# A TensorE loop of three turns over weight products and first-chunk rounds, 64x64 products in it, and a folded first output

## The diff under test

TensorE's program of the weight products and the first chunk's rounds becomes a loop of three turns with four places. In turn 0 each place runs six staged products and skips its round; in turns 1 and 2 it skips the products and runs a round. Waits take their counts from the turn, and three semaphores of free banks replace those of copies. All rounds use the 64x64 first tile. The first output sums the two rows of W0 that share a Gram entry, in 5 slots instead of 8; the Gram entries are read back by eight loads instead of one, and VectorE adds the two weight rows. The cube of the first chunk goes into `acc_ps` as before and that of the second into `t2_ps[0]`; it is copied and stored by itself, ahead of the first output.

```diff
-GRAM_SLOTS = 8
+GRAM_SLOTS = 5
-SQUARES = (1,)
+PARTS = (0, 6, 12, 18, STAGED)
...
+        cube_ps = [acc_ps, t2_ps[0]]
...
+                for side in range(2):
+                    load_gram(0, side, slice(0, 128), range(0, 2))
+                    load_gram(1, side, slice(0, 96), range(2, 4))
+                    load_gram(3, side, slice(96, 128), range(2, 4))
+                    load_gram(2, side, slice(0, 128), range(4, 5))
...
             def store_out(c):
+                cols = slice(c * CHUNK_B, (c + 1) * CHUNK_B)
+                sp.wait_ge(cube_copied, c + 1)
+                sp.dma_start(out[J:2 * J, cols], out_sb[:, 0, :]).then_inc(out_stored, 16)
                 sp.wait_ge(acc_copied, c + 1)
-                cols = slice(c * CHUNK_B, (c + 1) * CHUNK_B)
-                sp.dma_start(out[J:2 * J, cols], out_sb[:, 0, :]).then_inc(out_stored, 16)
                 sp.dma_start(out[0:J, cols], out_sb[:, 1, :]).then_inc(out_stored, 16)
...
+            def fold_rows():
+                dve.wait_ge(w_rows_loaded, 16)
+                dve.tensor_tensor(w_rows_sb[:, 0, :, :], w_rows_sb[:, 0, :, :], w_rows_sb[:, 1, :, :], ALU.add)\
+                    .then_inc(w_rows_folded, 1)
...
-                act.activation(out_sb[:, :, :].rearrange("p k b -> p (k b)"), acc_ps[:, :], ACT.Copy).then_inc(acc_copied, 1)
+                act.activation(out_sb[:, 0, :], cube_ps[c][:, 0:CHUNK_B], ACT.Copy).then_inc(cube_copied, 1)
                 act.wait_ge(acc_done, c + 1)
+                act.activation(out_sb[:, 1, :], acc_ps[:, CHUNK_B:], ACT.Copy).then_inc(acc_copied, 1)
...
+            def staged_part(part):
+                for i in range(PARTS[part], PARTS[part + 1]):
+                    if i < EXTRA_AT:
+                        near_product(i)
+                    elif i < FAR:
+                        extra_product(i - EXTRA_AT)
+                    elif i < ACROSS:
+                        far_product(i - FAR)
+                    else:
+                        across_product(i - ACROSS)
...
+            def first_tile(o, more):
+                r, rb = o % 2, o % RING
+                pe.wait_ge(xb_loaded[rb], 16 * GROUP_B * (o // RING + more + 1))
+                pe.wait_ge(z1_made, Z1_OPS * (o + RING * more + 1))
+                pe.wait_ge(t1_free, 2 * (o + RING * more) + 2)
+                pe.sem_inc(round_begun, 1)
...
             warm_up()
-            near_products()
-            extra_products()
-            far_products()
-            across_products()
-            for o in range(CHUNK_OCTS):
-                cubes(o)
+            pe.sem_inc(t1_free, T1_BANKS)
+            pe.sem_inc(t2_free, T2_BANKS)
+            pe.sem_inc(te_free, TE_BANKS)
+            with pe.Fori(0, 1 + CHUNK_OCTS // RING) as turn:
+                for k in range(RING):
+                    with pe.If(turn < 1):
+                        staged_part(k)
+                    with pe.Else():
+                        cubes(k, turn // 2)
             natural_products()
             output(0)
             for o in range(CHUNK_OCTS, OCTS):
-                cubes(o)
+                cubes(o, 0)
             output(1)
```

More of the change, by code:

```diff
@@ L44, with k30_kernel @@
 ROW_B = QUAD_B // 2
-SQUARES = (1,)
-def late_kernel(nc, x_dims, w0_turned, w0_rows, w1, out):
+PARTS = (0, 6, 12, 18, STAGED)
+def k30_kernel(nc, x_dims, w0_turned, w0_rows, w1, out):
     with ExitStack() as ctx:
@@ L64, in late_kernel @@
         te = sb("te", [P, FIELDS, SIDE_B])
-        gram = sb("gram", [P, 2, GRAM_SLOTS, SIDE_B])
+        gram = sb("gram", [P, 2, GRAM_SLOTS + 3, SIDE_B])
         v1 = sb("v1", [P, FIELDS, J])
@@ L78, in late_kernel @@
         te_slots = w0_sb[:, :, :].rearrange("p v h -> p (v h)").rearrange("p (c k b) -> p c k b", c=2, k=SLOTS_EACH)
-        w_rows_sb = sb("w_rows_sb", [P, GRAM_SLOTS, J])
+        w_rows_sb = sb("w_rows_sb", [P, 2, GRAM_SLOTS, J])
         w_cross = sb("w_cross", [P, FIELDS, FIELDS])
@@ L108, in late_kernel @@
         w_rows_loaded = sem("w_rows_loaded")
+        w_rows_folded = sem("w_rows_folded")
         x_loaded = [sem(f"x_loaded{n}") for n in range(X_PARTS)]
@@ L135, in late_kernel @@
         z2_made = sem("z2_made")
+        round_begun = sem("round_begun")
         t1_done = sem("t1_done")
@@ L138, in late_kernel @@
         te_done = sem("te_done")
-        t1_copied = sem("t1_copied")
-        t2_copied = sem("t2_copied")
-        te_copied = sem("te_copied")
+        t1_free = sem("t1_free")
+        t2_free = sem("t2_free")
+        te_free = sem("te_free")
         te_stored = sem("te_stored")
@@ L146, in late_kernel @@
         acc_done = sem("acc_done")
+        cube_done = sem("cube_done")
+        cube_copied = sem("cube_copied")
         acc_copied = sem("acc_copied")
@@ L154, in late_kernel @@
         CROSS_OPS = (1, 3, 5, 6)
-        NEAR_STORES, EXTRA_STORES = 8, 4
+        NEAR_STORES, EXTRA_STORES, GRAM_LOADS = 8, 4, 8
+        T1_BANKS, T2_BANKS, TE_BANKS = 4, 2, 1
         LATER = (CHUNK_OCTS, CHUNK_OCTS + 1)
@@ L263, in store_te @@
             def store_te(c):
-                sp.wait_ge(te_copied, CHUNK_OCTS * (c + 1))
+                sp.wait_ge(te_free, TE_BANKS + CHUNK_OCTS * (c + 1))
                 for side in range(2):
@@ L277, in store_te, with load_gram @@
                     .then_inc(te_slots_loaded, 16)
-                grams = bass.AP(d_te.tensor, d_te.offset,
-                                [[GRAM_SLOTS * SIDE_B, P], [S, 2], [1, GRAM_SLOTS * SIDE_B]])
-                sp.dma_start(gram[:, :, :, :].rearrange("p c k b -> p c (k b)"), grams).then_inc(gram_loaded, 16)
+                own = d_te[:, 0:FIELDS, :, :].rearrange("c (q m) h b -> q c m (h b)", q=BLOCKS)
+                def load_gram(q, side, rows, slots):
+                    width = len(slots) * SIDE_B
+                    source = own[q, side, :, q * EIGHT * SIDE_B:].rearrange("m (g n) -> m g n", n=width)
+                    target = gram[rows, side, slots.start:slots.stop, :].rearrange("p k b -> p (k b)")
+                    sp.dma_start(target, source).then_inc(gram_loaded, 16)
+                for side in range(2):
[3 more added lines that the diff above has]
+                    load_gram(2, side, slice(0, 128), range(4, 5))
             def store_out(c):
+                cols = slice(c * CHUNK_B, (c + 1) * CHUNK_B)
+                sp.wait_ge(cube_copied, c + 1)
+                sp.dma_start(out[J:2 * J, cols], out_sb[:, 0, :]).then_inc(out_stored, 16)
                 sp.wait_ge(acc_copied, c + 1)
-                cols = slice(c * CHUNK_B, (c + 1) * CHUNK_B)
-                sp.dma_start(out[J:2 * J, cols], out_sb[:, 0, :]).then_inc(out_stored, 16)
                 sp.dma_start(out[0:J, cols], out_sb[:, 1, :]).then_inc(out_stored, 16)
@@ L308, in _ @@
             load_extra()
-            sp.dma_start(w_rows_sb[:, :, :].rearrange("p k j -> p (k j)"), w0_rows).then_inc(w_rows_loaded, 16)
+            sp.dma_start(w_rows_sb[:, :, :, :].rearrange("p n k j -> p (n k j)"), w0_rows).then_inc(w_rows_loaded, 16)
             for n in range(2, X_PARTS):
@@ L460, in _ @@
             add_extra()
+            fold_rows()
             for o in range(CHUNK_OCTS, OCTS):
@@ L485, in copy_x @@
                 act.activation(xe[o % 2][:, :, 0:FIELDS], x[:, o * OCT:(o + 1) * OCT, :], ACT.Copy).then_inc(xe_copied, 1)
[L487 to L494, removed]
             def copy_t1_row(o, row):
@@ L499, in copy_t1_row @@
                 act.wait_ge(t1_done, 2 * o + 2)
+                if bank == 0:
+                    act.wait_ge(near_stored, 16 * NEAR_STORES)
                 target = t1[:, :, :].rearrange("p h (c b) -> p c h b", c=2)[:, :, :, at:at + ROW_B]
                 act.activation(target, t1_ps[bank % 4][:, :].rearrange("p (c b h) -> p c h b", c=2, h=FIELDS),
-                               ACT.Copy).then_inc(t1_copied, 1)
+                               ACT.Copy).then_inc(t1_free, 1)
             def copy_t2(o):
@@ L508, in copy_t2 @@
                 act.activation(target, t2_ps[o % 2][:, :].rearrange("p (c b s) -> p s c b", c=2, s=HALF), ACT.Copy)\
-                    .then_inc(t2_copied, 1)
+                    .then_inc(t2_free, 1)
             def copy_te(o):
@@ L516, in copy_te @@
                 act.activation(te[:, :, at:at + QUAD_B], te_ps[:, :].rearrange("p (b h) -> p h b", h=FIELDS),
-                               ACT.Copy).then_inc(te_copied, 1)
+                               ACT.Copy).then_inc(te_free, 1)
             def copy_acc(c):
+                if c == 0:
+                    act.wait_ge(acc_done, 1)
+                else:
+                    act.wait_ge(cube_done, c + 1)
+                    act.wait_ge(out_stored, 32 * c)
+                act.activation(out_sb[:, 0, :], cube_ps[c][:, 0:CHUNK_B], ACT.Copy).then_inc(cube_copied, 1)
                 act.wait_ge(acc_done, c + 1)
-                if c > 0:
-                    act.wait_ge(out_stored, 32 * c)
```

(98 more changed lines are left out.)

## The computation

```python
def _L0_rec_ref(inputs, W0, W1):       # inputs: 512 x 32 x 32 (batch, fields h, dims d)
    x = inputs
    res = []
    for W in (W0, W1):                 # W0: (32*32, 128), W1: (32*128, 128), float32
        prev = x.shape[1]
        z = jnp.einsum('bhd,bmd->bhmd', inputs, x).reshape(b, n * prev, k)
        x = jnp.einsum('bpd,pj->bjd', z, W)
        res.append(x)
    return jnp.sum(jnp.concatenate(res, axis=1), axis=-1)
```

## Where the time went without the edit

| | us |
|---|---|
| median of three runs | 154.6 (154.34 to 154.69) |
| the profiled execution's own time | 154.76 |
| span of the profiled execution | 152.7 |
| TensorE busy | 147.3 (96% of the span) |
| TensorE weight loads busy (beside the products) | 114.9 (75%) |
| VectorE busy | 64.3 (42%) |
| ScalarE busy | 59.7 (39%) |
| GpSimd busy | 36.1 (24%) |
| TensorE's share of the chain of waits | 96% |

### Its profile

The page is one execution under the profiler, slowest core; times in us unless marked ns, Lnnn a source line. Parts: engine busy times, 40 slices in busy tenths (PEclk is TensorE's granted clock), DMA queues, the critical chain, the costliest instruction groups (busy, mean ns, idle before and its releaser), DMA issues.

```text
span 152.7 us, 4010 instructions
## 1 busy us (share of the span) xinstructions
PE 147.3 (96%) x1756; PEld 114.9 (75%) x1756; DVE 64.3 (42%) x125; ACT 59.7 (39%) x109; POOL 36.1 (24%) x77
## 2 busy tenths in 40 slices
PE   6999999999999999999999999999989999999991
PEld 5742444699999998434888888898978988888880
DVE  0924900057677730799996000089997000000000
ACT  3076678666766665000100000198866730000001
POOL 8994000024444444400000000055730000000000
PEclk9999999999999999999999999999999999999999
DMA  5999999928999984999937300004110048537001
GB/s 168 340 316 336 261 233 310 302 54 340 318 283 289 345 296 100 366 307 314 416 103 267 145 4 0 0 26 122 39 39 4 4 94 210 112 129 288 0 0 69
DMA packets 17425, 28.05 MB, mean 184 GB/s; under 512 B 1984, under 2 KB 10432, under 8 KB 16960
## 3 DMA queue, kind: packets, MB, share of 16 engines
q1 hardware_dynamic: 15360, 25.69, 53.3%
q0 software_dynamic: 2048, 2.10, 5.1%
HBM read 17.30 MB, written 10.49 MB: 182 GB/s over the span
## 4 chain that ended last, share of the span: by engine, by line
PE 96%; issue 1%; ACT 0%; POOL 0%; POOLq 0%
PE acc_ps L703 18%; PE t_ps L645 10%; PE t_ps L677 10%; PE te_ps L692 9%; PE acc_ps L707 9%; PE t_ps L657 6%; PE acc_ps L717 5%; PE t_ps L623 4%; PE t_ps L609 4%; PE t_ps L617 4%; PE acc_ps L585 4%; PE t_ps L592 3%; PE t_ps L628 2%; PE acc_ps L714 2%; PE t_ps L679 1%; PE t_ps L600 1%
## 5 line engine op out<-in xcount | busy, mean ns | idle before, releaser
L335 POOL DMA_DIRECT2D xb<-x_dims x64 | 31.5, 500 | 75.3 <-PE te_ps L692 75.1
L703 PE MATMUL acc_ps<-t,v 128*128 128x256 f32 x128 | 28.2, 381 | 0.0
L703 PEld LDWEIGHTS acc_ps<-t,v 128*128 128x128 f32 x128 | 24.2, 190 | 4.2 <-issue 1.0
L402 DVE TENSOR_TENSOR z<-x 128x384 f32<-128x384 f32 x16 | 8.9, 557 | 43.1 <-PE t_ps L679 38.1
L415 DVE TENSOR_TENSOR z<-x 128x1024 f32<-128x1024 f32 x16 | 19.5, 1217 | 0.0
L501 ACT ACTIVATE t<-t_ps 128x512 f32<-128x512 f32 x16 | 8.7, 596 | 26.7 <-PE t_ps L657 26.7
L679 PE MATMUL t_ps<-xb,z 128*64 128x64 f32 x256 | 18.3, 225 | 0.0
L677 PE MATMUL t_ps<-xb,z 128*64 128x64 f32 x256 | 18.3, 225 | 0.0
L677 PEld LDWEIGHTS t_ps<-xb,z 128*64 128x64 f32 x256 | 16.1, 138 | 1.5
L692 PE MATMUL te_ps<-xb,xe 128*48 128x128 f32 x256 | 16.7, 273 | 0.0
L645 PE MATMUL t_ps<-xb,z 128*128 128x128 f32 x128 | 16.3, 281 | 0.0
(11 more groups left out here) (63 smaller groups left out, 157.0 us busy)
## 6 DMA issues: line engine op xcount, KB each, us to landing
d_te<-te SPq DMA_DIRECT2D x4, 768.0 KB, 10.0
w_sb<-w SPq DMA_DIRECT2D x8, 256.0 KB, 5.3
xb<-x_dims POOLq DMA_DIRECT2D x64, 32.0 KB, 4.7
x<-x_dims SPq DMA_DIRECT2D x4, 512.0 KB, 8.6
v<-d_row SPq DMA_DIRECT2D x1, 2048.0 KB, 9.9
gram<-d_te SPq DMA_DIRECT2D x2, 1024.0 KB, 5.8
d_row<-te SPq DMA_DIRECT2D x4, 256.0 KB, 3.3
d_flip<-te SPq DMA_DIRECT2D x4, 256.0 KB, 3.3
```

The costliest lines, as they stand in the source:

```text
L335: pool.dma_start(xb[r][rows, b, :, :].rearrange("p g f -> p (g f)"), x_dims[rows, cols])\
L703: pe.matmul(cube, v1[:, h, :], t1[:, h, :], start=(h == 0), stop=False)
```

## On the chip

The edit saved 5.3% of the run time.

The changed kernel takes 146.53 us (median of four runs, 145.92 to 147.12) against 154.64 us: a ratio of 0.947, 95% interval 0.941 to 0.953. The profiled execution is one of 147.12 us, so its stages add up to less than the median's gain: the span fell from 152.7 to 145.3 us.

A forecast was written before the change was run, and what follows sets the result against it. TensorE was taken to bound the kernel, with 96% of the chain of waits: 154.6 - 7.1 (first tiles) - 2.6 (folded output) - 0.6 (end) + 2.8 (jumps) = 147.1 us, range 144.6 to 151.5.

The forecast's parts named there:

- First tile: First chunk's rounds: 64x64 products cut a round's first tile from 1.98 to 1.09 us, saving 7.1 us over eight rounds.
- The transfers can follow: First chunk's gram, issued at 80.18 us and used near 90 us, arrives in time though eight loads replace one.
- Folded first output: First output of both chunks: 5 slots instead of 8, 10 passes instead of 16, saving 2.6 us.
- End: Kernel's end: last store no longer 0.4 us behind another, last copy 0.2 us shorter; 0.6 us saved together.
- Tests and jumps: On TensorE: twelve tests, their jumps and two turns back; 14 jumps at about 0.2 us add 2.8 us.
- The way to slower: Loop's four long skips and two jumps back each stop TensorE 2.0 us for code: 156.3 us; slower given 0.12.
- the stops of 0.47 us: TensorE's gaps in dense 64x64 rounds, up to 0.47 us, nothing waited for; half of one priced a jump.

## Afterwards

### Why the forecast total was right, and one of its reasons was not

The main cause of the 8.1 us gain is that the first chunk's rounds run 64x64 products, 3.05 us a round instead of 3.94, and that they can do so because TensorE repeats them from a loop: together these two give 5.0 us, from 151.5 to 146.5. The folded first output and the split store give the other 3.2 us. Neither the 64x64 form nor the loop does it alone. With the fold in place, 128x128 products take 151.5 us as straight code and 152.2 us in the loop; 64x64 products take 162.6 us as straight code and 146.5 us in the loop.

What stops the straight 64x64 code is its own supply. It had gaps of 3.77, 1.70 and 3.47 us with nothing waited for, at a DMA share of 1.0, and during the long ones or soon after the granted clock fell from 2.4 to 1.2 GHz, so that a narrow tile took 1.71 us instead of 0.87. With the same instructions, and the weight moves held back until the rounds were over, the share was 0.17, the longest gap 0.86 us and the clock full: the rounds took 29.2 us instead of 40.2. That the transfers cause the long gaps is thereby shown.

That what comes late is the code is shown by the packets of the instruction queue q8: every gap over 0.15 us with nothing waited for in the straight 64x64 code, long or short, ended 1.3 to 1.6 us after one of them had landed. Beside the transfers these packets started late, the second one at 37.62 us instead of 34.09, while each took about as long as without them. In the loop none moved from 28.60 to 66.72 us, that is in the whole of turns 1 and 2. That q8 is TensorE's queue is inferred from its count, which follows TensorE's code: 17 packets (0.28 MB) in the straight 64x64 kernel, 13 (0.21 MB) in the looped one, which has four fewer rounds of code. What holds the packets back beside the transfers stays open.

The Trainium skill, "Runtime: NRT & Kernel Launch", section "Instruction fetch mechanics", says that the sequencer refills its instruction memory over a DMA queue of its own in blocks of 16 KiB, at a cost mostly hidden. The packets here are of that size; the hiding fails in the dense rounds, by up to 3.77 us. The same section gives TensorE room for 2048 instructions. Turns 1 and 2 of the loop ran without a packet, which agrees, but no run here shows the size.

Point by point:

- First tile, forecast 7.1 us less: eight rounds of 3.05 us were met, and the first tiles themselves save 6.9 us. The rounds as a whole shortened by 5.6 us, because round 5 began 1.23 us late: its transfer into `xb` shared the DMA engines with the large weight loads. With those loads held back it began only 0.19 us late, and round 6, whose transfer now ran beside them, 1.11 us; the kernel as a whole took 149.1 us then, 2.6 us more. "The transfers can follow" was said of the Gram rows alone; the transfers that did not quite follow were these.
- Folded first output, forecast 2.6 us less: 1.30 us in each chunk, as forecast. The eight Gram loads were in time. Fold and split store alone gave 151.5 us, 3.2 us less than the kernel before.
- End, forecast 0.6 us less because half of the output is copied and stored earlier: 0.76 us.
- Tests and jumps, forecast 2.8 us more (14 jumps at 0.2 us each): this term was mis-sized; the runs show some 1.1 us at most, 0.85 in turn 0 and 0.24 at the jump back. In turn 0 the staged products took 0.85 us longer (0.41 in the loop with 128x128 products), and turns 1 and 2 showed rounds 3.05 us apart with the jumps between them; the jump back was passed in 0.24 us with 128x128 products in the loop and in 0.19 us with the large loads held back, where round 5 did not wait for its transfer. The span did lose 2.8 us in all, but mostly to other things: besides the 0.85 in turn 0, 1.23 before round 5, 0.69 in the second chunk's straight 64x64 code (whose stops grew from 0.80 to 1.10 us), and 0.04. So the total fits partly by luck.
- The way to slower, 156.3 us if jumps land on code not yet there: it did not happen. Four code packets moved in turn 0, without a stop of TensorE over 0.15 us. The danger lay on the other side, in straight code without jumps. The forecast saw the stops of 0.47 us in the dense second chunk and used them only as a price for jumps; in the first chunk, with the DMA engines nine tenths busy, the same stops would have been up to 3.77 us.

### What to carry to other kernels

Stops on TensorE with nothing waited for, in a stretch of many small products, are a warning: making another stretch as dense can cost more than it saves if transfers fill the DMA engines there. A loop whose code was fetched in a first turn of few and long instructions, and repeated by the later turns, removed these stops here at some 1 us. That first turn was not quiet for the DMA engines, whose share was 0.92 in it; it had some 70 matmul passes in 23.5 us, where eight dense rounds have some 900 in 25.7. Before pricing a denser form from another stage of the same kernel, compare the DMA share of the two stages and how much code each needs: the 128x128 rounds of the kernel before moved four code packets in 31.3 us at a share of 0.83 and never stopped, the straight 64x64 rounds seven in 40.2 us at 0.87. To see such a stop in a trace, look for an instruction packet that lands just before TensorE resumes.

### What was not expected of the hardware

- The same 64x64 rounds as straight code took 25.7 us at a DMA share of 0.12 (the second chunk of the kernel with the loop undone), 29.2 at 0.17 and 40.2 at 0.87. The first two stand close in share and 3.5 us apart; why was not tried.
- In the straight 64x64 kernel TensorE came back from a gap of 3.77 us at half clock, and the full clock returned only at 45.5 us, 5.5 us after the gap had ended. A second gap of 1.70 us was followed by a full clock for 1.1 us and then by half the clock from 48.9 to 52.3 us; narrow tiles took 1.71 us in both stretches.
- Turn 0 of the loop, with its tests and skips, cost TensorE 0.41 to 0.85 us in three looped kernels. Half of the 0.85 is the first staged pair, at 1.28 us instead of 0.86; with the large loads held back the same pair took 0.86 us.
